# Expert part turned round (features on the partitions, gates first), with the next group's first weights, bias columns and keys made inside it, and new orders in both attention groups

## The edit

`output(p, c)` now takes the second weights as the stationary side and the hidden tile (448 tokens) as the moving one, so that 128 output features by 448 tokens add up in two PSUM banks over all 9 passes. The gates are therefore multiplied onto the hidden tile: the transposed gates are split, spread to 128 partitions by two matmuls for each expert (`gate_rows`), and VectorE multiplies each Silu result by them (`gated`); ScalarE makes the rounded copy from that product. At the end the sum goes to SBUF, is transposed and added to x once. The logits come ahead of the first hidden product, and so do the bias columns of the following group's first layer; that layer's split weights and the keys of its first item are made at the end of the expert part. The root of the variances is one power on GpSimd. The first w1 split is made in quarters. The lists of `ORDERS` are new for both groups; in the first, stages such as the writes of q and k stand earlier on the DMA queue, and in the second the stages that the expert part now does are gone.

```diff
+        m["wide"] = {which: [sb(f"{which}{part}odd", shape, F32R) for part in "HL"]
+                     for which, shape in (("w1", [128, C, HID]), ("w2", [128, HC, D]))}
+        m["wh"], m["wl"] = (tile[:, :, :].rearrange("p c h -> p (c h)").rearrange("p (i c d) -> p i c d", i=4, c=C)
+                            for tile in m["wide"]["w1"])
+        m["kHL"] = m["wide"]["w2"][0][:, :, :].rearrange("p a b -> p (a b)")[:, 0:2 * C * SCP]\
+            .rearrange("p (n c s) -> p n c s", n=2, c=C)
+        m["bvB"] = sb("bvB", [128, C, S])
...
-        experts(nc, t, m, sg)
+        experts(nc, t, m, sg, [Layer(name) for name in GROUPS[1]])
...
-        hf = sb("hf", [128, 2, TOK])
+        hf = sb("hf", [128, 4, TOK])
+        xn = hf[0:S, :, :].rearrange("p a t -> p (a t)")[:, 0:B * D].rearrange("p (n d) -> p n d", n=B)
+        pick = sb("pick", [E, E, 128], F32R)
+        gH, gL = sb("gH", [E, TOK], F32R), sb("gL", [E, TOK], F32R)
...
     "L0": {
-        "sp": """CL0.2 FL0.1 ML0.4 ML0.5 WL0.4 QD0.0 KD0.0 CL0.3 QR0.0 QD0.1 KR0.0 ML0.6 KD0.1 CL0.8 QR0.1 ML0.7 QD0.2
...
+        "sp": """FL0.1 QD0.0 KD0.0 QR0.0 KR0.0 CL0.2 ML0.4 QD0.1 KD0.1 ML0.5 QR0.1 KR0.1 QD0.2 CL0.3 KD0.2 QR0.2 KR0.2
...
+            def silu(p, k):
+                act.wait_ge(*sg.at("h_psum", p, k + 1))
+                if k >= 4 or p:
+                    act.wait_ge(*sg.at("h_lo", p, k - 3))
+                act.activation(hf[:, k % 4, :], PS[:, k % 4, 0:TOK], ACT.Silu).then_inc(sg["h_act"], 1)
             for p in range(npass):
+                silu(p, 0)
+                silu(p, 1)
+                if p:
+                    act.wait_ge(*sg.at("y_psum", p - 1))
                 for k in range(HC):
-                    act.wait_ge(*sg.at("h_psum", p, k + 1))
-                    if k >= 2 or p:
-                        act.wait_ge(*sg.at("h_lo", p, k - 1))
-                    if p:
-                        act.wait_ge(*sg.at("y_psum", p - 1))
-                    for dst in (hf[:, k % 2, :], hT[0][:, k, :]):
-                        ins = act.activation(dst, PS[:, k % 4, 0:TOK], ACT.Silu)
-                    ins.then_inc(sg["h_hi"], 1)
+                    act.wait_ge(*(sg.at("h_gate", 0, (p - 1) * HC + k + 1) if p else sg.at("h_act", p, k + 1)))
+                    act.activation(hT[0][:, k, :], hf[:, k % 4, :], ACT.Identity).then_inc(sg["h_hi"], 1)
+                    if k + 2 < HC:
+                        silu(p, k + 2)
                     if p == 0 and k == 2:
                         high("w1", 1)
+                if p == 0:
+                    act.wait_ge(*sg.at("g_tpsum", 0))
+                    act.activation(gH[:, :], PS[0:E, 6, 0:TOK], ACT.Identity).then_inc(sg["g_hi"], 1)
...
+            act.wait_ge(*sg.after("w_in", un))
+            act.wait_ge(*sg.at("h_psum", npass - 2))
+            for i in W_ORDER:
+                weight_high(act, m, after, i, m["wh"]).then_inc(sg["w_hi"], 1)
+            act.wait_ge(*sg.at("y_psum", npass - 1, 1))
+            act.activation(yT[:, 0, :], PS[:, 4, 0:TOK], ACT.Identity).then_inc(sg["y_sb"], 1)
...
+            act.wait_ge(*sg.at("y_psum", npass - 1, 2))
+            act.activation(yT[:, 1, :], PS[:, 5, 0:TOK], ACT.Identity).then_inc(sg["y_sb"], 1)
+            act.wait_ge(*sg.after("b_col", un))
+            for c in range(C):
+                act.wait_ge(*sg.after("k_psum", un, c + 1))
+                act.activation(m["kHL"][:, 0, c, :], PS[:, K_BANK[c], 0:SCP], ACT.Identity,
+                               bias=after.bias_col(m, "bk", c)).then_inc(sg["k_sb"], 1)
...
+        @block.gpsimd
+        def _(pool):
+            pool.wait_ge(*sg.at("x_moments", 0))
+            pool.tensor_scalar(m["root"][:, 1, :], m["mv"][:, :, 1], EPS, 1.0, ALU.add, ALU.mult)\
+                .then_inc(sg["root_step"], 1)
+            pool.wait_ge(*sg.at("root_step", 0, 1))
+            pool.tensor_tensor(m["rs"][:, :], m["root"][:, 1, :], m["power"][:, :], ALU.pow).then_inc(sg["root_step"], 1)
...
-            def add_output(p, n):
-                y = PS[0:S, 4 + n % 2, 0:D]
-                dve.wait_ge(*sg.at("y_psum", p, n + 1))
-                if p == 0:
-                    dve.tensor_tensor(x[:, n, :], y, x[:, n, :], ALU.add).then_inc(sg["y_acc"], 1)
-                else:
-                    if n == 0:
-                        dve.wait_ge(*sg.at("gates_set", 0))
-                    dve.wait_ge(*sg.at("y_acc", p - 1, n + 1))
-                    dve.scalar_tensor_tensor(x[:, n, :], y, gates[:, n, p - 1:p], x[:, n, :], ALU.mult, ALU.add)\
-                       .then_inc(sg["y_acc"], 1)
+            def gated(p, k):
+                if k == 0:
+                    dve.wait_ge(*sg.at("g_psum", 0, p))
+                dve.wait_ge(*sg.at("h_act", p, k + 1))
+                dve.tensor_tensor(hf[:, k % 4, :], hf[:, k % 4, :], PS[:, 6 + p % 2, 0:TOK], ALU.mult)\
+                   .then_inc(sg["h_gate"], 1)
+            def split_hidden(p, k):
+                dve.wait_ge(*sg.at("h_hi", p, k + 1))
+                dve.tensor_tensor(hT[1][:, k, :], hf[:, k % 4, :], hT[0][:, k, :].bitcast(F32), ALU.subtract)\
+                   .then_inc(sg["h_lo"], 1)
...
+            low("w2", 1)
+            low("w1", 2)
+            for p in range(1, npass):
+                gated(p, 0)
                 for k in range(HC):
-                    dve.wait_ge(*sg.at("h_hi", p, k + 1))
-                    dve.tensor_tensor(hT[1][:, k, :], hf[:, k % 2, :], hT[0][:, k, :].bitcast(F32), ALU.subtract)\
-                       .then_inc(sg["h_lo"], 1)
-                    if p == 0 and k == 2:
-                        low("w1", 1)
-                if p == 0:
-                    two_best()
-                if p + 1 == npass:
-                    dve.wait_ge(*sg.at("c_root_step", 0))
-                    dve.wait_ge(*sg.at("ctx_in0", 0))
-                    for k in range(3):
-                        normalised_context(dve, m, 0, 0, k, cxn).then_inc(sg["cxn"], 1)
+                    if k + 1 < HC:
+                        gated(p, k + 1)
+                    split_hidden(p, k)
...
+            for k, i in enumerate(W_ORDER):
+                dve.wait_ge(*sg.after("w_hi", un, k + 1))
+                weight_low(dve, m, after, i, m["wh"], m["wl"]).then_inc(sg["w_lo"], 1)
+            dve.wait_ge(*sg.at("c_hi", 0))
+            dve.tensor_tensor(m["cL"][:, :, 0:SC], cxT[:, :, :], m["cH"][:, :, 0:SC].bitcast(F32),
+                              ALU.subtract).then_inc(sg["c_lo"], 1)
+            for n in range(B + 1):
+                if n < B:
+                    dve.wait_ge(*sg.at("yt_psum", 0, n + 1))
+                    dve.tensor_tensor(x[:, n, :], PS[0:S, Y_BANK[n], 0:D], x[:, n, :], ALU.add).then_inc(sg["x_new"], 1)
+                if n:
+                    dve.wait_ge(*sg.at("x_new", 0, n))
+                    token_moments(dve, m, n - 1, "x_stats").then_inc(sg["x_stats"], 1)
+            for n in range(B):
+                dve.wait_ge(*sg.at("x_stats", 0, n + 1))
+                token_moments(dve, m, n, "x_moments").then_inc(sg["x_moments"], 1)
+            for c in range(C):
+                dve.wait_ge(*sg.after("k_sb", un, c + 1))
+                high, low_part = (m["kHL"][:, part, c, :] for part in range(2))
+                dve.scalar_tensor_tensor(low_part, PS[:, K_BANK[c], 0:SCP], after.bias_col(m, "bk", c),
+                                         high.bitcast(F32), ALU.add, ALU.subtract).then_inc(sg["k_lo"], 1)
...
-                if k == 0:
+                if p == 0 and k < 6:
+                    pe.wait_ge(*sg.at("w1q_lo", 0, k // 2 + 1))
+                elif p == 0 or k == 0:
                     pe.wait_ge(*sg.at("w1_lo", p))
                 if k >= 4 or p:
-                    pe.wait_ge(*sg.at("h_hi", p, k - 3))
+                    pe.wait_ge(*sg.at("h_act", p, k - 3))
                 for c in range(C):
                     ins = split_product(pe, PS[:, k % 4, 0:TOK],
                                         [part[:, c, k * 128:(k + 1) * 128] for part in w["w1"][p % 2]],
                                         [part[:, c, :] for part in hn], c == 0, c == C - 1)
                 ins.then_inc(sg["h_psum"], 1)
-            def output(p, n):
-                if n == 0:
+            def output(p, c):
+                if c == 0:
                     pe.wait_ge(*sg.at("w2_lo", p))
-                if n >= 2 or p:
-                    pe.wait_ge(*sg.at("y_acc", p, n - 1))
+                if c == 0 and p == 0:
+                    pe.wait_ge(*sg.after("b_col", un))
                 for hc in range(HC):
-                    if n == 0:
+                    if c == 0:
                         pe.wait_ge(*sg.at("h_lo", p, hc + 1))
-                    ins = split_product(pe, PS[0:S, 4 + n % 2, 0:D], [part[:, hc, n * S:(n + 1) * S] for part in hT],
-                                        [part[:, hc, :] for part in w["w2"][p % 2]], hc == 0, hc == HC - 1)
```

(158 more changed lines are left out.)

400 lines of the change are left out of this document (192 added, 208 removed).

## The computation

```python
def moe_ffn(x, gate_w, exp_w1, exp_w2, sh_w1, sh_w2):
    ...
    sh = jnp.einsum('nd,hd->nh', xf, sh_w1)
    sh = jax.nn.silu(sh)
    sh = jnp.einsum('nh,dh->nd', sh, sh_w2)
    logits = jnp.einsum('nd,ed->ne', xf, gate_w)
    topk_vals, topk_idx = jax.lax.top_k(logits, K)
    topk_gates = jax.nn.softmax(topk_vals, axis=-1)
    ...
    h = jnp.einsum('nd,ehd->neh', xf, exp_w1)
    h = jax.nn.silu(h)
    eo = jnp.einsum('neh,edh->ned', h, exp_w2)
    sel = jnp.einsum('ned,ne->nd', eo, gates)
    return (sh + sel).reshape(b, s, d)
hn = rmsnorm(h, norm3_w)
return h + moe_ffn(hn, gate_w, exp_w1, exp_w2, sh_w1, sh_w2)
```

## Where the time went without the edit

| what | before |
|---|---|
| median of 3 runs, us | 849.52 (848.25 to 852.77) |
| the profiled execution's own time, us | 847.83 |
| its span on the slowest core, us | 846.1 (others from 835.1) |
| PE busy, us (share) | 708.0 (84%) |
| PEld busy | 624.1 (74%) |
| DVE busy | 476.3 (56%) |
| ACT busy | 416.5 (49%) |
| POOL busy | 100.2 (12%) |
| PE busy in 340 to 500 us, us | 155.7 of 160, granted clock 1.00 |
| granted clock in 500 to 520, 520 to 540, 540 to 600 us | 0.81, 0.84, 0.75 |

### Profiler output for the unedited kernel

The page is one execution under the profiler, slowest core; times in us unless marked ns, Lnnn a source line. Parts: engine busy times, 40 slices in busy tenths (PEclk is TensorE's granted clock), DMA queues, the critical chain, the costliest instruction groups (busy, mean ns, idle before and its releaser), DMA issues. The chain is left out here.

```text
span 846.1 us, 15885 instructions; the slowest of 8 cores (835.1 to 846.1 us)
## 1 busy us (share of the span) xinstructions
PE 708.0 (84%) x5890; PEld 624.1 (74%) x5890; DVE 476.3 (56%) x1259; ACT 416.5 (49%) x848; POOL 100.2 (12%) x139
## 2 busy tenths in 40 slices
PE   0549789888697859999999997879799988799896
PEld 0547678777586659999899997758678867677776
DVE  5726646576466456655556446454556436476653
ACT  3215547443463555554555443434766366275663
POOL 4320100023020000000000002201002102220120
PEclk9978979788798959999999997758989989898899
DMA  6597653567675043143333002976601345978300
GB/s 166 181 201 169 114 97 83 131 160 161 124 161 102 2 134 144 58 118 115 80 111 124 27 1 80 219 175 134 114 2 51 83 98 132 183 134 170 77 2 23
DMA packets 87149, 93.89 MB, mean 111 GB/s; under 512 B 56488, under 2 KB 81440, under 8 KB 83616
## 3 DMA queue, kind: packets, MB, share of 16 engines
q1 hardware_dynamic: 86096, 91.87, 46.7%
q10 hardware_dynamic: 976, 1.00, 0.4%
HBM read 72.50 MB, written 20.35 MB: 110 GB/s over the span
## 5 line engine op out<-in xcount | busy, mean ns | idle before, releaser
L1397 PE MATMUL psum<-kS,qS 128*112 128x376 f32 (+1 forms) x384 | 120.4, 390 | 64.2 <-DMA qS<-q_scratch 32.9
L1397 PEld LDWEIGHTS psum<-kS,qS 128*112 128x112 f32 x384 | 65.8, 203 | 88.0 <-DMA qS<-q_scratch 35.6
L1423 PE MATMUL psum<-qS,kS 128*125 128x224 f32 (+1 forms) x448 | 95.4, 315 | 6.9 <-ACT qS L1039 2.2
L1423 PEld LDWEIGHTS psum<-qS,kS 128*125 128x125 f32 (+1 forms) x448 | 75.8, 203 | 22.3 <-ACT L2P L1026 5.9
L1176 DVE TENSOR_REDUCE L2mx<-psum 112x1 f32<-112x375 f32 x128 | 65.4, 543 | 47.3 <-PE psum L1397 46.3
L196 PE MATMUL psum<-MOEw2H,MOEhH 128*112 128x256 f32 x288 | 81.2, 282 | 4.3 <-DVE x_all L1656 4.3
L196 PE MATMUL psum<-MOEw2L,MOEhH 128*112 128x256 f32 x288 | 80.8, 281 | 0.0
L196 PE MATMUL psum<-MOEw2H,MOEhL 128*112 128x256 f32 x288 | 80.8, 281 | 0.0
L1562 ACT ACTIVATE MOEhf<-psum 128x448 f32<-128x448 f32 x72 | 39.9, 554 | 68.8 <-PE psum L196 64.5
L1026 ACT ACTIVATE L0P<-psum 125x448 f32<-125x448 f32 (+1 forms) x112 | 57.3, 543 | 33.3 <-PE psum L1429 18.0
L1026 ACT ACTIVATE L2P<-psum 125x448 f32<-125x448 f32 (+1 forms) x112 | 56.9, 544 | 20.8 <-PE psum L1423 17.4
(11 more groups left out here) (287 smaller groups left out, 1775.3 us busy)
## 6 DMA issues: line engine op xcount, KB each, us to landing
kS<-k_scratch SPq DMA_DIRECT2D x32, 376.0 KB, 7.2
w1f<-ffn_w_dram SPq DMA_DIRECT2D x9, 1024.0 KB, 8.8
w2f<-ffn_w_dram SPq DMA_DIRECT2D x9, 1024.0 KB, 4.8
qS<-q_scratch SPq DMA_DIRECT2D x48, 168.0 KB, 3.7
k_scratch<-L0kHL SPq DMA_DIRECT2D x32, 188.0 KB
kS<-k_scratch SPq DMA_DIRECT2D x32, 188.0 KB, 8.2
k_scratch<-L2kHL SPq DMA_DIRECT2D x32, 188.0 KB
attn_w<-attn_w_dram SPq DMA_DIRECT2D x5, 1024.0 KB, 5.6
```

What stands on the lines that cost most here:

```text
L1397: ins = pe.matmul(PS[0:S, 2 + k % 2, n * y.KP:(n + 1) * y.KP], qS[:, un.par, h // 2, h % 2, :], kS[:, un.par, h // 2, 0:y.KP], start=n == ...
L1423: ins = pe.matmul(PS[0:y.KS, k % 2, 2 * S * n:2 * S * (n + 1)], kS[:, un.par, j, kt * y.KS:(kt + 1) * y.KS], qS[:, un.par, j, :, :], start ...
```

## Timing with the edit

Change in run time: -3.3%.

| | before | after |
|---|---|---|
| median, us | 849.19 (848.25 to 852.77, 4 runs) | 820.87 (820.07 to 825.47, 4 runs) |
| ratio, 95% interval | | 0.967 (0.9624 to 0.9716) |
| span of the slowest core, us | 846.1 | 818.4 |

The kernel is 28 us faster, 3.3%. The prediction was 828.5 us, range 815 to 842.

The account below looks back on a forecast made before the run. The prediction took TensorE to bound the middle of the expert part. Outputs 15, entrance -3, end of the expert part 7 and new orders 2 summed to 21 us saved: 828.5 us, between 815 and 842.

Parts of the forecast that it names:

- Outputs of the nine passes: Expert part, TensorE: 48 long products replace 96 short ones a pass, VectorE waits go, gate rows cost 3.2 us; net 15 us saved.
- VectorE's added work hides: Expert passes: eight gate multiplications of 0.622 us, 5 us a pass, fit under the 10 us of hidden products.
- The entrance: First expert pass: choosing and setting gates before the outputs, and bias columns before the first hidden product, cost 3 us.
- The end of the expert part: Before the second group's value products: bias columns made early and keys overlapped with the moments take 7 of 14.5 us off.
- The new orders: New order lists of both attention groups: could not be priced, given 2 us of saving.

## Looking back

### Why the prediction was right in direction and short in size

The kernel became 28.3 us faster (849.19 to 820.87 us), where 21 us were forecast. The main cause is two savings of nearly like size. Turning the outputs round took 15.6 us off when it was done alone (ratio to the kernel before 0.9817). The new order lists took 18 us off when they were added to all the rest (0.9877 to 0.967). Step by step, from kernels that have one thing more each: turned round, 15.6 us off; the next group's bias columns, weights and keys made early on top, 5.1 us back on (0.9877); the first group's new lists, 8.1 off (0.9782); the second group's, 9.5 off (0.967). Together that is 28.1 us. The interval of each ratio is about half a per cent, 4 us, to either side, so the 5.1 and the 8.1 are uncertain by about as much; the stretches of the traces give 4.8 and 10.3 us for these two. The first group's lists alone on the kernel before gave 12 us (0.9859), which agrees with 8.1 within the intervals.

The total came out nearer than its parts. Without the orders the forecast was 19 us, and everything but the orders gave 10.4 (0.9877). The orders were put at 2 us and gave 18. With 18 us for the orders and its other terms as they stood, the forecast would have been about 812 us, below its own range. That the measured time lies inside the range is thus partly luck: two errors of opposite sign.

- **Outputs of the nine passes: the mechanism was right, the gate rows were priced too low.** The forecast was 15 us net: 48 products of 448 columns instead of 96 of 256, 1.6 us a pass, 4 us of waits for VectorE's additions gone, 3.2 us paid for the gate rows. First to last output product went from 183.7 to 170.1 us, 13.6 us. Without the gate rows and the multiplications the same stretch took 164.4 us: the turn itself gave 19.3 us, where 18 were forecast, and the gates cost 5.7. A pair of gate rows costs TensorE 0.8 us, twice the 0.4 of two more products. By the Trainium skill, "TensorE: Matmul & The Clock Gate", section "Wait — 56ns, not 53.3ns?", back-to-back matmuls at full clock start N / 2.4 GHz plus about 2.5 ns apart, which gives 189 ns for 448 columns and 109 for 256 and, as an estimate from that page, 1.4 us a pass. The traces have 203 and 118 ns, 7 and 8% more, and 1.6 us; the measurement decides.
- **VectorE's added work hides: right.** The 64 multiplications take 0.619 us each, and between the first and the last output product TensorE has no wait on any of the eight cores; before there were 3.5 to 5.3 us of waits, for the additions to x.
- **The entrance: the charge of 3 us was too low, and half of its reason was wrong.** It became 4.7 us longer (23.2 to 27.9 us). The gates had no part in it: with the turned part alone the entrance was 22.1 us, shorter than before. The 24 bias products account for it. They take 5.26 us at half clock while the first hidden product's operands wait ready; moved behind the fifth hidden product they take 2.73 us, the first hidden product starts right behind the logits, and the entrance is 25.2 us. It would be shorter still, but the clock falls to half once more behind them, for 3.4 us on seven of eight cores.
- **The end of the expert part: 7 us were forecast for bias columns made early and for keys overlapped with the moments, and the step that failed is that this would pay by itself.** The interval that the forecast looked at did shrink as it said: from the last output to the first value product of the second group, 14.8 us before and 7.7 after. But the gain did not reach the scores by itself. From the last output to the first scores of the second group the time fell by 6.7 us (43.9 to 37.2), but with the second group's lists put back it is 43.1 us, hardly less than before: TensorE runs its list in order, and the old list has 164 operations ahead of the first scores, the new one 140. With both groups in their old lists TensorE's waits in this stretch rose from 6.3 to 11.8 us, which used up what was saved. Alone, with its cost at the entrance, the preparation lost about 5 us (22.1 + 45.2 against 28.3 + 43.8). Whether the second group's new list needs it was not measured.
- **The new orders: the term that was mis-sized.** "The new orders I can't price; I give them 2 us" stood for 18 us. The trace of the kernel before had the evidence: in 240 us of the first group (50 to 290 us) TensorE waited 11.5 us in one piece for the first keys to come back, 13.8 us for queries, and 10.0 us on issue, and ran at a mean granted clock of 0.86. With the new lists alone the first of these was 3.7 us, the last 2.3, and the clock 0.89. The queries' wait did not change (13.9). Over all eight cores, up to the expert part, the new lists alone took 4.5 us off TensorE's waits (73.3 to 68.8) and 1.8 us off its busy time for the same operations (223.1 to 221.3), at a mean clock of 0.90 instead of 0.88. Which moves in the list do this was not isolated.

The sum by stretches is -10.6 (first group) + 4.7 (entrance) - 13.6 (outputs) - 9.9 (second group) = -29.4 us, against the 28.3 us of the medians.

### What to carry to other kernels

When a diff moves entries of a static order, read the longest single waits of the in-order engine in the groups concerned, and price the orders from them; a small guess for what can't be priced was the largest error here. Work that was made ready early was worth nothing here until the consumer's list asked for it early, so price the two together. One-column products cost half inside a stream at full clock (the same 24 took 2.73 us there and 5.26 us in front), but look at what follows them: the clock fell to half behind them, and that took about 1.5 us back. The move still won 2.7 us of entrance. And check a forecast by its parts: one that comes close in total can have two large errors that cancel.

### What the runs showed of the hardware

- On core 0 of the changed kernel forty small products in a row (16 of 8 columns, 24 of one) kept TensorE busy for over 8 us, from 296.22 to 304.21 us, and the next products of 448 columns still started 0.37 us apart, the 1.2 GHz level, until 307.3 us; then 0.20 us, the 2.4 GHz level. With the 24 moved behind the fifth hidden product, the products of 448 columns started at 293.04 us and came 0.37 us apart until 296.9 us. Over the eight cores the first products of 448 columns ran at the lower level for 3.4 to 5.7 us with the 24 in front (median 5.3) and for 3.1 to 5.7 us without them (median 4.1). So the 5 us of one-column products bought no earlier rise.
- With the 24 one-column products in the middle of the full-clock stream, the granted clock fell from 1.00 to 0.50 at or just behind them on all eight cores, although TensorE had no gap: on core 0 it was 1.00 until 303.87 us and 0.50 until 307.28 us.
- Two products with 8 rows of operands between products of 128 rows: the four steps around them are 0.30, 0.31, 0.29 and 0.31 us instead of 0.20 (starts at 361.16, 361.46, 361.77, 362.06, 362.37, then 362.57 us), 0.8 us for the pair instead of 0.4.
- In the profiled executions before and after, products of 448 columns held a distance of 203 ns, and before those of 256 columns 118 ns, for over 160 us on end on all eight cores at a granted clock of 1.00.
